# Two transformer layers on one core: the second gate's halves ahead of the ninth feed-forward tile, and the last outputs added and stored in parts

**Profile.** One profiled execution on the slowest core, in us unless ns is written; L12 is line 12 of the kernel. 1 busy time (PEld: TensorE's weight loads), 2 busy tenths in 40 slices (PEclk: granted clock), 3 DMA queues, 4 the chain that ended last, 5 costly groups with the idle time before them and its releaser, 6 DMA issues. The chain is left out here.

```text
span 1230.8 us, 21042 instructions
## 1 busy us (share of the span) xinstructions
PE 1173.3 (95%) x6434; PEld 980.0 (80%) x6434; DVE 972.3 (79%) x2082; ACT 959.5 (78%) x2036; POOL 931.3 (76%) x941
## 2 busy tenths in 40 slices
PE   6999899869999999999999999999999999888998
PEld 4778788647888888888888888888888888766888
DVE  6777312267999999999999899999999999769765
ACT  3788522248999999999999999999999999974432
POOL 1544422379999999999999999999999999845321
PEclk9999999878999999999999999999999999998879
DMA  6454300103011010110101101011010100001001
GB/s 211 167 180 154 104 1 1 30 1 99 10 44 36 18 49 6 52 35 18 35 19 53 30 23 35 19 52 31 22 36 18 53 18 23 18 1 60 1 18 52
DMA packets 56205, 56.36 MB, mean 46 GB/s; under 512 B 2976, under 2 KB 44320, under 8 KB 56096
## 3 DMA queue, kind: packets, MB, share of 16 engines
q1 hardware_dynamic: 55280, 54.42, 13.9%
q10 hardware_dynamic: 816, 0.60, 0.2%
HBM read 36.14 MB, written 18.87 MB: 45 GB/s over the span
## 5 line engine op out<-in xcount | busy, mean ns | idle before, releaser
L1168 POOL TENSOR_TENSOR a_g<-a_g,a_e 128x128 f32<-128x128 f32 (+7 forms) x256 | 361.7, 1428 | 5.4 <-ACT a_e L1027 2.7
L1235 DVE CUSTOM_DVE_ANT_0 a_e<-a_scores,a_g 128x128 f32<-128x128 f32 (+7 forms) x256 | 189.9, 756 | 27.2 <-issue 13.5
L1264 DVE SCALAR_TENSOR_TENSOR l_rot<-a_bank,a_bias,a_sin 64x512 f32<-64x512 f32 x256 | 192.0, 750 | 3.7
L1027 ACT ACTIVATE a_e<-a_e,a_nmax 128x128 f32<-128x128 f32 (+7 forms) x256 | 192.2, 778 | 0.0
L1036 ACT ACTIVATE a_e<-a_g 128x128 f32<-128x128 f32 (+7 forms) x256 | 176.2, 688 | 13.6 <-POOL a_g L1168 13.1
L1403 PE MATMUL a_bank<-ident,a_g 128*128 128x128 f32 x1152 | 169.9, 275 | 9.2 <-POOL a_g L1168 4.0
L1018 ACT ACTIVATE a_g<-a_scores 128x128 f32<-128x128 f32 (+7 forms) x256 | 162.7, 651 | 17.7 <-PE a_scores L80 13.5
L1183 POOL TENSOR_TENSOR l_rot<-l_rot 128x512 f32<-128x512 f32 x128 | 165.2, 1290 | 11.8 <-DVE l_rot L1264 11.7
L1403 PEld LDWEIGHTS a_bank<-ident,a_g 128*128 128x128 f32 x1152 | 136.2, 141 | 23.5 <-POOL a_g L1168 8.4
L1318 DVE SCALAR_TENSOR_TENSOR acc<-a_bank,a_rec,acc 128x256 f32<-128x256 f32 x256 | 107.0, 478 | 28.0 <-PE a_bank L1446 28.0
L78 PE MATMUL a_bank<-xt_hi,a_w_hi 128*128 128x512 f32 x256 | 108.5, 424 | 7.8 <-DVE l_rot L1264 4.2
(11 more groups left out here) (246 smaller groups left out, 3362.7 us busy)
## 6 DMA issues: line engine op xcount, KB each, us to landing
v_scr<-f_v_out SPq DMA_DIRECT2D x64, 256.0 KB, 2.4
a_v<-v_scr SPq DMA_DIRECT2D x32, 512.0 KB, 4.6
a_raw<-in_w_qkv SPq DMA_DIRECT2D x16, 385.5 KB, 3.3
acc<-in_x SPq DMA_DIRECT2D x4, 512.0 KB, 7.1
a_raw_o<-in_w_o SPq DMA_DIRECT2D x16, 128.0 KB, 2.1
out<-acc SPq DMA_DIRECT2D x8, 256.0 KB, 2.1
f_raw_v<-in_w_qkv SPq DMA_DIRECT2D x3, 518.0 KB, 5.5
f_idx<-in_idx SPq DMA_DIRECT2D x2, 688.0 KB, 10.3
```

The source lines that it names most:

```text
L1027: act.activation(r, r, ACT.Exp, bias=nmax[:, w.batch, t:t + 1], scale=1.0).then_inc(exp_done, 1)
L1168: pool.tensor_tensor(a, a, e[:, t % 4, 0:(t + 1) * P], ALU.mult).then_inc(mult_done, 1)
L1235: dve.tensor_tensor_reduce(e[:, j % 4, 0:(j + 1) * P], scores[j % 2][:, score_columns(j)], g[:, j % 4, 0:(j + 1) * P], SCALE, 0.0, ALU.mul ...
L1264: last = dve.scalar_tensor_tensor(out=rot_b[b:b + 64, m % 2, :], in0=ps[a:a + 64, :], scalar=bias[a:a + 64, mat:mat + 1], in1=sin[a:a + 64 ...
```

**Old kernel.**

| | before |
| --- | --- |
| median of 3 runs | 1230.92 us (1227.86 to 1235.57) |
| profiled execution | 1232.51 us |
| its span, first to last instruction | 1230.8 us |
| mean granted TensorE clock | 0.972 |
| busy share of the span: PE, DVE, ACT, POOL | 95%, 79%, 78%, 76% |

**Task.**

```python
xn = layernorm(x)
# attention branch: a gate per batch and column, no softmax
Xn = layernorm(xn) * gamma + beta
Q, K, V = split(Xn @ W_in + b_in)
K, V = rotary(K), rotary(V)                      # first 128 columns
A = 0.5 * sum_over_sequence(cos_sim(K) * cos_sim(V)) + 0.5
attn = (A[:, None, :] * Q) @ W_out + b_out + xn
# feed-forward branch, H = 640, weights made ternary (-m, 0, m)
h = square(relu(xn @ ternarize(w_fc).T))
out = x + attn + h @ ternarize(w_proj).T
```

**Change tried.** ScalarE writes the upper half of the eighth hidden tile and then that of the second gate before the ninth tile's ReLU, and VectorE makes the gate's lower half before it squares the ninth tile. `outputs` computes the attention part of both row tiles first and signals it by itself (`ya_done`); VectorE adds that part on this signal. For the last call, the feed-forward part of the last row tile goes to another bank, each of the two row tiles has a signal, an addition and a store of its own.

```diff
--- before.py
+++ after.py
@@ -1573,6 +1573,7 @@
         hle_done = sem("b_hle_done")
         hlo_done = sem("b_hlo_done")
         y_done = sem("b_y_done")
+        ya_done = sem("b_ya_done")
         attn_added = sem("b_attn_added")
         out_done = sem("b_out_done")
         stored = sem("b_stored")
@@ -1592,10 +1593,14 @@
             sp.dma_start(w_raw[:, 1, :], w_proj_d).then_inc(w_raw_in, 16)
             sp.dma_start(cos[:, :, :], cos_d).then_inc(tables_in, 16)
             sp.dma_start(sin[:, :, :], sin_d).then_inc(tables_in, 16)
-            for n in range(2 * G):
+            for n in range(2 * G - 1):
                 sp.wait_ge(out_done, n + 1)
                 sp.dma_start(out_v[n], acc[:, 2 * n:2 * n + 2, :]).then_inc(stored, 16)
-            sp.wait_ge(stored, 16 * 2 * G)
+            for i in range(2):
+                n = 2 * G - 1
+                sp.wait_ge(out_done, n + 1 + i)
+                sp.dma_start(out_v[n][:, i:i + 1, :], acc[:, 2 * n + i:2 * n + i + 1, :]).then_inc(stored, 16)
+            sp.wait_ge(stored, 16 * (2 * G + 1))
 
         @block.scalar
         def _(act):
@@ -1664,15 +1669,17 @@
             relu(0)
             for n in range(NH):
                 burst_ends = n >= 2 * HT - 1 and n % HT == HT - 1
+                if n == 7:
+                    hidden_upper(n)
+                    gate_upper(1)
                 if n + 1 < NH and not burst_ends:
                     relu(n + 1)
-                hidden_upper(n)
+                if n != 7:
+                    hidden_upper(n)
                 if n + 1 < NH and burst_ends:
                     relu(n + 1)
                 if n == 3:
                     gate_upper(0)
-                if n == 7:
-                    gate_upper(1)
 
         @block.gpsimd
         def _(pool):
@@ -1832,8 +1839,8 @@
                 dve.tensor_tensor(t, t, c_row[:, g // 2, :].unsqueeze(1).to_broadcast([P, TG, D]),
                                   ALU.add).then_inc(cadd_done, 1)
 
-            def add_output(n):
-                dve.wait_ge(y_done, n + 1)
+            def add_attention(n):
+                dve.wait_ge(ya_done, n + 1)
                 dve.wait_ge(cadd_done, n // 2 + 1)
                 for i in range(2):
                     t = 2 * n + i
@@ -1841,9 +1848,22 @@
                         out=acc[:, t, :], in0=bank[5 + 2 * (n % 2)][:, i * D:(i + 1) * D],
                         scalar=scale[:, t:t + 1], in1=acc[:, t, :], op0=ALU.mult, op1=ALU.add)
                 last.then_inc(attn_added, 1)
+
+            def add_output(n):
+                dve.wait_ge(y_done, n + 1)
                 dve.wait_ge(attn_added, n + 1)
                 t = acc[:, 2 * n:2 * n + 2, :]
                 dve.scalar_tensor_tensor(out=t, in0=bank[4 + 2 * (n % 2)][:, :].rearrange("p (t n) -> p t n", t=2),
+                                         scalar=wprod[:, 1:2], in1=t, op0=ALU.mult,
+                                         op1=ALU.add).then_inc(out_done, 1)
+
+            def add_last(i):
+
+                n = 2 * G - 1
+                dve.wait_ge(y_done, n + 1 + i)
+                dve.wait_ge(attn_added, n + 1)
+                t = acc[:, 2 * n + i, :]
+                dve.scalar_tensor_tensor(out=t, in0=bank[(4 + 2 * (n % 2), 0)[i]][:, i * D:(i + 1) * D],
                                          scalar=wprod[:, 1:2], in1=t, op0=ALU.mult,
                                          op1=ALU.add).then_inc(out_done, 1)
 
@@ -1896,24 +1916,29 @@
             hidden_lower(5)
             gated_weights(1)
             hidden(7)
-            hidden(8)
             hidden_lower(7)
             gate_lower(1)
+            hidden(8)
             hidden(9)
             hidden_lower(9)
             for g in range(G):
                 add_row(g)
             for g in range(2, G):
-                add_output(2 * g - 4)
-                add_output(2 * g - 3)
+                for n in (2 * g - 4, 2 * g - 3):
+                    add_attention(n)
+                    add_output(n)
                 for n in range(HT * g, HT * (g + 1)):
                     hidden(n)
                     if n % 2 == 0 and n > HT * g:
                         hidden_lower(n - 1)
                 if HT * (g + 1) % 2 == 0:
                     hidden_lower(HT * (g + 1) - 1)
-            for n in range(2 * (G - 2), 2 * G):
+            for n in range(2 * (G - 2), 2 * G - 1):
+                add_attention(n)
                 add_output(n)
+            add_attention(2 * G - 1)
+            add_last(0)
+            add_last(1)
 
         @block.tensor
         def _(pe):
@@ -2021,14 +2046,19 @@
                     t = 2 * k + i
                     o = bank[5 + 2 * k][:, i * D:(i + 1) * D]
                     r = slice(g * CH + t * P, g * CH + (t + 1) * P)
-                    split_products(pe, o, [(xt_hi[:, kt, r], xt_lo[:, kt, r], g_hi[:, g // 2, kt, :],
-                                            g_lo[:, g // 2, kt, :]) for kt in range(KT)])
-                    o = bank[4 + 2 * k][:, i * D:(i + 1) * D]
+                    last = split_products(pe, o, [(xt_hi[:, kt, r], xt_lo[:, kt, r], g_hi[:, g // 2, kt, :],
+                                                   g_lo[:, g // 2, kt, :]) for kt in range(KT)])
+                last.then_inc(ya_done, 1)
+                for i in range(2):
+                    t = 2 * k + i
+                    o = (bank[0] if (n, i) == (2 * G - 1, 1) else bank[4 + 2 * k])[:, i * D:(i + 1) * D]
                     for j in range(HT):
                         s = slice(t * P, (t + 1) * P)
                         pe.matmul(o, ht_hi[g % 2][:, j, s], w_proj[:, j, :], start=(j == 0), stop=False)
                         last = pe.matmul(o, ht_lo[g % 2][:, j, s], w_proj[:, j, :], start=False,
                                          stop=(j == HT - 1))
+                    if n == 2 * G - 1 and i == 0:
+                        last.then_inc(y_done, 1)
                 last.then_inc(y_done, 1)
 
             setup()
```

**Forecast.** TensorE was taken to bound the kernel where the change acts, busy all 35.5 us from 1191.0 to 1226.5. 2.2 - 0.1 + 1.2 + 0.1 = 3.4 us off 1230.9 gave 1227.5 us, between 1223.5 and 1231.5.

**Effect.** The edit hardly moved the run time (-0.28%).

| | before | after |
| --- | --- | --- |
| median | 1233.60 us (20 runs) | 1230.66 us (20 runs, 1225.11 to 1232.84) |
| ratio to before, 95% interval | | 0.9972 (0.9962 to 0.9982) |
| profiled execution's span | 1230.8 us | 1229.2 us |
| mean granted clock | 0.972 | 0.969 |

What follows compares the result with a forecast made beforehand.

Steps and rivals of the forecast that it cites:

- The wait at the gate: TensorE's 2.23 us wait before the first output products, for VectorE's lower half of the second gate: all gone, 2.2 us saved.
- Giving back at most 0.1 us to VectorE's queue: Before the eleventh tile: VectorE's additions move up only about 1.1 us, TensorE has four tiles first; at most 0.1 us lost.
- the term that the prediction put at nothing: Attention additions away from the end merely start earlier, in VectorE's slack (23.1 of 35.5 us busy); no term in the sum.
- 1.2 us for the additions: After the last matmul: one 256-column addition of 0.44 us instead of additions of 0.88 and 0.75 us, 1.2 us less.
- 0.1 us for the store: Last store, 2.6 us from the last addition's end to the end: half the bytes may give 0.1 us.
- The feared second store behind the first: At the end, the second small store queues another 2.6 us; with the gate's wait merely replaced, about 1232.3 us.

**Why the prediction was right, and which of its terms was too small.**

The prediction was 1227.5 us against a median of 1230.92 us of the first three runs, 3.4 us less, and within 1%. Measured were 1230.66 us and, against the runs beside it, a ratio of 0.9972 (0.9962 to 0.9982), which is 3.5 us less (2.2 to 4.7). The forecast held, with luck in two places. The time itself missed by 3.2 us and lies near the upper end of the stated 1223.5 to 1231.5 us, because the first three runs of before were low: over twenty runs their median was 1233.60 us. And the sum agrees partly because terms missed in opposite directions. In the two traces, from the ninth hidden tile's first matmul to the end, the saving is 3.09 us.

**Main cause: TensorE no longer waits for the second gate's lower half, and only one small addition follows its last matmul.** The first saves 2.37 us, the second with a smaller last store 1.68 us, and 0.96 us of it is given back, because TensorE now waits once, for 0.73 us, for VectorE. Each part was run alone. With only the gate's halves moved, the kernel took 0.9974 of before (0.9963 to 0.9985), and the last stage was 2.0 us shorter. With only the outputs changed it took 0.9990 (0.9977 to 1.0003), which by itself could be nothing; its trace has 1.56 us less in the last stage, gained after the last matmul began.

**The wait at the gate was said to go entirely, worth 2.2 us: right.** TensorE stood idle for 2.23 us before, with a product to start whose operand VectorE had not written. After the change it starts that product without a pause, 2.04 us instead of 4.41 us behind the ninth tile's first matmul. The prediction told the reason by ScalarE, whose copy stood behind a ReLU that waited for TensorE, and named VectorE's subtraction only as a duration. The run with ScalarE's order alone shows that this is half of the reason: the copy began 0.39 us after the ninth tile's first matmul, as early as in the change, and TensorE still waited 2.22 us. VectorE had the same ReLU's consumer ahead of its own gate work. So ScalarE's order paid only together with VectorE's. VectorE's alone was not run; in the trace of before its next operation ahead of the gate's half began at 1184.80, and its operand came from ScalarE at 1184.58, so by this estimate VectorE's order alone would have gained some 0.2 us.

**Giving back at most 0.1 us to VectorE's queue: the wait was foreseen, its size was far too small.** The prediction said that VectorE moves up only 1.1 us where TensorE moves up 2.2, that four tiles of TensorE's work cover the difference, and that the early attention additions cost nothing, as they fall into VectorE's slack. Relative to the ninth tile's first matmul, TensorE moved up 2.37 us. VectorE's square of the eleventh tile, which frees a bank for TensorE, moved up 1.06 us (from 13.98 to 12.92 us behind) in the run with only the gate's halves moved, as forecast, but only 0.56 us (to 13.42) with the whole change. Before, that square ended at 1196.82 and TensorE used the bank at 1197.94; after, TensorE started 0.13 us behind the square, so the room before was 1.12 - 0.13 = 0.99 us. With the gate's halves alone 1.31 - 0.99 = 0.32 us of delay is what this leaves, and the stretch from the first output product to the last matmul grew by 0.44 us, to 40.11; TensorE idled for 0.25 us. With the whole change it is 1.81 - 0.99 = 0.82 us, and the stretch grew by 0.96 us, to 40.63; TensorE idled for 0.73 us.

The other half of the loss lies in the term that the prediction put at nothing. In the whole change VectorE paused for 0.46 and 0.10 us between the attention additions and the feed-forward one of the first two output calls, which now have a wait each, and for 0.03 us before; that is the 0.50 us between 12.92 and 13.42. VectorE has no slack there: these additions stand between 4.62 us of row additions and the square. With one wait for both the pauses were 0.03 us, the square stood at 12.92 us and TensorE's wait was 0.23 us. With the row additions that aren't needed yet moved behind the next hidden tiles, TensorE waited for nothing there, the stretch fell from 40.63 to 39.80 us, near the 39.67 us of before, and the kernel took 0.9951 of before (0.9935 to 0.9967).

The Trainium skill, on the page Perfetto Trace Analysis, in the section on identifying dependency chains, says that instructions which wait on several engines may have event-semaphore instructions put ahead of them for the additional waits. The 0.46 us pause is in keeping with such an extra instruction on the queue, but the traces don't show one, and the run with the row additions late had the same two waits with a gap of 0.10 us. So what makes the pause 0.46 us in one place and 0.10 us in another stays open. A transfer on the DMA queue named "instruction" followed the pause by 0.6 to 0.9 us in all three traces that have it, and came at another place where the pause was missing, so the pause may belong to the loading of the program and not to the wait.

**The end was given 1.2 us for the additions and 0.1 us for the store: the first right, the second, for which the prediction had no row, too small.** From the last matmul's start to the end of the last addition it took 1.98 us before and 0.80 us after, 1.18 us less. From there to the end of the span it took 2.6 us before and 2.1 us after, 0.5 us less; by the DMA issues a store of 256 KB lands in 2.1 us and one of 128 KB in 1.7 us. With the last addition and store whole again, behind the early attention addition, 2.54 us followed the addition and the last stretch took 3.60 us, between the 4.57 us of before and the 2.89 us after. Of the three traces of a whole last store, this one, before and the gate's halves alone, the shortest has 2.5 us behind the addition; with only the outputs changed it was 2.2 us. So the smaller store's gain is hardly chance, though each of these is a single execution. The Trainium skill, page DMA: Bandwidth & Descriptors, section on the anatomy of one DMA (for the GpSimd path), gives a fixed 2.0 us and the bytes over 436 GB/s; by it half of 256 KB would be worth an estimated 0.3 us, more than the 0.1 us forecast and less than the 0.4 to 0.5 us measured here on SyncE's queue.

**The feared second store behind the first didn't come.** The first small addition ended at 1225.92 and the second at 1227.11 us, so the first store was issued 1.2 us ahead, and the span ended 1.7 us after the second one's issue all the same.

Summed in the prediction's terms: 2.37 for 2.2, -0.96 for -0.1, 1.18 for 1.2, and 0.5 for 0.1, which is 3.09 for 3.4 us. Too small a loss and too small a gain at the store nearly cancelled.

**What to carry to other kernels.**

A wait that ends with one engine's write can run through the queues of two; look for what stands ahead of the work on each of them, and move both, since moving one alone may give nothing (2.22 us of wait with ScalarE's order alone, none with both). When the engine that sets the pace is moved up, ask by how much its suppliers move up with it: here the supplier moved 0.56 us for 2.37, and the wait was gone once work on its queue that nobody needed yet (3.5 us of row additions) stood behind what TensorE waited for. Splitting a signal in two puts a second wait on a queue, so ask whether that queue has slack at that very place: here 0.50 us of pauses came with it where there was none. Behind the last matmul leave only the smallest addition and the smallest store; where the single execution's span wanders by more than the change is worth, measure from an instruction just ahead of the change.

**What was not expected of the hardware.**

TensorE's clock in the second gate's product, ahead of everything that the change touches on TensorE, was not the same in each execution: from the first matmul of that product to its end the granted clock was 0.55 before and 0.78 in the run with the row additions late, after 0.50 in both (half of full speed, 1.2 GHz) for over 7 us. What TensorE had done until then was the second gate's many one-column matmuls and two hidden tiles, the same instructions in both. Stretches: length, busy us by engine, then the granted clock, DMA share, GB/s; before, then with the row additions late:

```profile
1177.60:1182.10 4.50, 4.41 (x11) 3.54 (x12) 0.73 (x2) 1.09 (x2) 1.26 (x1) 0.55 0.00 0
1170.00:1177.60 7.60, 7.54 (x33) 6.17 (x33) 4.53 (x12) 1.22 (x4) 1.91 (x2) 0.50 0.00 1
```

```profile
1178.90:1182.00 3.10, 3.01 (x11) 2.63 (x12) 1.62 (x3) 1.72 (x3) 1.27 (x1) 0.78 0.00 0
1171.00:1178.90 7.90, 7.83 (x35) 6.47 (x34) 5.14 (x13) 1.78 (x4) 2.52 (x2) 0.50 0.00 1
```

The same eight matmuls take 3.78 us before, 3.63 us in the change and 2.59 us with the row additions late. They do not differ alone: the 32 one-column matmuls some 12 us ahead of them took 5.07 us, 3.66 us and 4.74 us in the same three traces.

All eight traces fall into these three kinds. Times in us:

| traces | 32 one-column matmuls | the eight matmuls | from the first of the 32 to the ninth tile |
| --- | --- | --- | --- |
| before; last store whole; one wait | 4.97 to 5.07 | 3.78 | 16.2 |
| the change; gate alone; outputs alone | 3.66 to 3.67 | 3.62 to 3.63 | 14.5 |
| row additions late; ScalarE's order alone | 4.74 | 2.59 | 14.5 |

Over the 32 matmuls the granted clock was 0.71 before, 0.97 in the change and 0.76 with the row additions late, so the clock fell to half at a different point of the same work and came back at a different point. Only the first kind has an idle time of TensorE ahead of the 32 (0.24 us before); whether that has to do with it is not shown. This is 1.7 us between kinds that do not go by what the variants change, and one more reason to compare by stretches.
